# Two small attentions: two pairs of score banks, all scores issued before the first turned weights, score differences one tile ahead

### What is the reference?

```python
# first: _L0_xattn_ref (queries see keys 0..q of the same sequence), d = 32
scores = jnp.einsum('bhqd,bhqwd->bhqw', q, k_win)
e = jnp.exp(scores - m); probs = e / denom
ctx = jnp.einsum('bhqw,bhqwd->bhqd', probs, v_win)
x = x + ctx @ o_w.T + o_b
# second: _L0_attn_ref, d = 64
scores = jnp.einsum('bqhd,bkhd->bhqk', q, k) * SCALE
attn = jax.nn.softmax(scores, axis=-1)
out = jnp.einsum('bhqk,bkhd->bqhd', attn, v).reshape(b, s, H * DH)
x = x + out @ Wo + bo
```

### What was edited?

The scores of tiles 0 and 2 go to banks 0 and 1, those of tiles 1 and 3 to banks 2 and 3, so scores of tile t wait only for the reading of tile t-2. The transposed weights move from banks 2 and 3 to 6 and 7, and the four projections go to banks 0 to 3 once those are read. TensorE now issues the scores of all four tiles before the first transposes, in both attentions. VectorE does `soften` one tile further ahead of `weigh`; in the second attention the residuals come later, in the first they come partly earlier. ScalarE's order is the same.

```diff
+        score_bank = lambda t: 2 * (t % 2)
+        y_bank = lambda t: t
...
-                if t >= 1:
-                    pe.wait_ge(s_free if mask else shifted, t)
+                if t >= 2:
+                    pe.wait_ge(s_free if mask else shifted, t - 1)
...
-                        last = nc.tensor.matmul(bank(b)[:, hp * SQ:(hp + 1) * SQ], s.BQ[:, hp, 2 * t + b, :],
+                        last = nc.tensor.matmul(bank(score_bank(t) + b)[:, hp * SQ:(hp + 1) * SQ], s.BQ[:, hp, 2 * t + b, :],
...
             def values(t):
                 pe.wait_ge(p_ready, t + 1)
                 if t >= 1:
                     pe.wait_ge(pt_out, t)
+                elif queries:
+                    queries.tensor(pe, NT - 1)
...
-                if t >= 2:
-                    pe.wait_ge(x_done, t - 1)
-                linear_to_tokens(nc, bank(6 + t % 2), oT, t, s.w[w_out], 0, D, groups).then_inc(y_ps, 1)
+                pe.wait_ge(s_free if mask else shifted, 3 + t // 2)
+                linear_to_tokens(nc, bank(y_bank(t)), oT, t, s.w[w_out], 0, D, groups).then_inc(y_ps, 1)
...
-            if mask:
-                scores(0), scores(1), values(0), scores(2), context(0), values(1), scores(3), context(1)
-                values(2), project(0), context(2), values(3), project(1), context(3), project(2), project(3)
-            else:
-                scores(0)
-                for t in range(NT):
-                    if t + 1 < NT:
-                        scores(t + 1)
-                    if t >= 1:
-                        project(t - 1)
-                    values(t)
-                    context(t)
-                project(NT - 1)
+            scores(0), scores(1), scores(2), scores(3), values(0), context(0), values(1), context(1), project(0)
+            values(2), context(2), project(1), values(3), project(2), context(3), project(3)
...
             def soften(t):
                 if t >= 2:
-                    dve.wait_ge(exped, t - 1)
+                    dve.wait_ge(p_ready, t - 1)
...
-            soften(0)
-            for t in range(NT):
-                weigh(t)
-                if t + 1 < NT:
-                    soften(t + 1)
-                other(2)
-                if t >= 1 and not mask:
-                    residual(t - 1)
+            soften(0), soften(1), weigh(0), other(2), soften(2), weigh(1), other(2), soften(3), weigh(2), other(2)
+            residual(0), weigh(3), other(2), residual(1)
             if beside:
                 beside.finish(dve, ch)
-            if mask:
-                for t in range(NT - 1):
-                    residual(t)
+            residual(2)
```

More of the change, by code:

```diff
@@ L374, in values @@
                     pe.wait_ge(pt_out, t)
+                elif queries:
+                    queries.tensor(pe, NT - 1)
                 for hp in range(HP):
-                    last = nc.tensor.transpose(bank(2 + hp // 4)[:, hp % 4 * P:(hp % 4 + 1) * P],
+                    last = nc.tensor.transpose(bank(6 + hp // 4)[:, hp % 4 * P:(hp % 4 + 1) * P],
                                                pr[:, t % 2, hp, :, :].rearrange("p b k -> p (b k)"), s.ident[:])
@@ L420, in residual @@
                 dve.wait_ge(y_ps, t + 1)
-                nc.vector.tensor_tensor(s.X[:, t, :], bank(6 + t % 2), s.X[:, t, :], ALU.add).then_inc(x_done, 1)
+                nc.vector.tensor_tensor(s.X[:, t, :], bank(y_bank(t)), s.X[:, t, :], ALU.add).then_inc(x_done, 1)
                 dve.wait_ge(x_done, t + 1)
@@ L426, in soften @@
                 if t >= 2:
-                    dve.wait_ge(exped, t - 1)
+                    dve.wait_ge(p_ready, t - 1)
                 dve.wait_ge(s_ps, t + 1)
-                both = s.PS[:, 0:2, :].rearrange("p b (h k) -> p b h k", k=SQ)
+                both = s.PS[:, score_bank(t):score_bank(t) + 2, :].rearrange("p b (h k) -> p b h k", k=SQ)
                 if mask:
@@ L490, in _ @@
                 nc.scalar.copy(pT[:, t % 2].rearrange("p h n -> p (h n)"),
-                               s.PS[:, 2:4, :].rearrange("p b n -> p (b n)")).then_inc(pt_out, 1)
+                               s.PS[:, 6:8, :].rearrange("p b n -> p (b n)")).then_inc(pt_out, 1)
                 act.wait_ge(o_ps, t + 1)
```

### Where does the old version spend its time?

The page is one execution under the profiler, slowest core; times in us unless marked ns, Lnnn a source line. Parts: engine busy times, 40 slices in busy tenths (PEclk is TensorE's granted clock), DMA queues, the critical chain, the costliest instruction groups (busy, mean ns, idle before and its releaser), DMA issues. The chain is left out here.

```text
span 1492.4 us, 26863 instructions
## 1 busy us (share of the span) xinstructions
PE 1406.8 (94%) x11240; PEld 1060.4 (71%) x11240; DVE 738.1 (49%) x1369; ACT 519.3 (35%) x870; POOL 370.3 (25%) x228
## 2 busy tenths in 40 slices
PE   7989988899979999999999999999999999797997
PEld 6858774545457788888788888887888876333885
DVE  6669779789654323323322233233223332686754
ACT  3434222323121153333432533434324344332633
POOL 7120100000141322221322222213131311223941
PEclk9789969999999999999999999999999999899998
DMA  5411200102034121111111211111112015103000
GB/s 208 170 70 65 78 1 1 78 0 85 0 99 141 55 64 33 53 38 58 36 55 33 64 33 47 43 52 39 56 35 64 23 42 187 85 0 134 1 1 28
DMA packets 49574, 88.03 MB, mean 59 GB/s; under 512 B 28584, under 2 KB 41136, under 8 KB 46128
## 3 DMA queue, kind: packets, MB, share of 16 engines
q1 hardware_dynamic: 49456, 86.32, 16.7%
HBM read 76.61 MB, written 9.70 MB: 58 GB/s over the span
## 5 line engine op out<-in xcount | busy, mean ns | idle before, releaser
L1381 POOL TENSOR_TENSOR ctx_hi<-ctx_raw,one 128x1536 fp32r<-128x1536 f32 (+1 forms) x32 | 91.5, 2860 | 562.2 <-DMA ctx_raw<-in_ctx 319.1
L1571 ACT COPY ET<-PS 128x512 f32<-128x512 f32 (+1 forms) x224 | 129.6, 585 | 276.9 <-PE PS L1479 202.0
L1670 DVE TENSOR_SCALAR_CACHE_REDUCE E<-PS 128x384 f32<-128x384 f32 (+1 forms) x256 | 131.8, 571 | 182.5 <-PE PS L1456 180.5
L1639 DVE TENSOR_TENSOR V<-PS,vbias 128x512 f32<-128x512 f32 (+1 forms) x104 | 71.7, 690 | 192.6 <-PE PS L1423 192.5
L1423 PE MATMUL PS<-wv_lo,ctx_hi 128*128 128x512 f32 (+1 forms) x416 | 128.4, 409 | 0.0
L1423 PE MATMUL PS<-ctx_raw_r,wk_hi 128*128 128x384 f32 (+1 forms) x512 | 128.2, 355 | 0.0
L1578 ACT ACTIVATE E<-E,peak 128x1601 f32<-128x1601 f32 x64 | 103.5, 1623 | 66.9 <-DVE peak L1675 66.9
L1479 PE MATMUL PS<-ident,E 128*128 128x128 f32 (+1 forms) x832 | 122.9, 273 | 0.0
L1423 PE MATMUL PS<-ctx_hi,wk_hi 128*128 128x384 f32 (+1 forms) x512 | 120.6, 357 | 1.9 <-POOL ctx_raw_r L1384 1.9
L1423 PE MATMUL PS<-wv_hi,ctx_hi 128*128 128x512 f32 (+1 forms) x416 | 121.1, 413 | 0.9 <-ACT qT L1543 0.9
L1384 POOL TENSOR_TENSOR ctx_raw_r<-ctx_raw,ctx_hi 128x1536 fp32r<-128x1536 f32 (+1 forms) x32 | 117.0, 3656 | 2.5
(11 more groups left out here) (328 smaller groups left out, 2241.4 us busy)
## 6 DMA issues: line engine op xcount, KB each, us to landing
ctx_raw<-in_ctx SPq DMA_DIRECT2D x24, 768.0 KB, 4.3
ctx_raw<-in_ctx_first SPq DMA_DIRECT2D x8, 900.0 KB, 4.6
rel_scr<-rel_out SPq DMA_DIRECT2D x8, 640.0 KB, 3.6
fwk<-in_fwk SPq DMA_DIRECT2D x1, 4096.0 KB, 12.6
fwv<-in_fwv SPq DMA_DIRECT2D x1, 4096.0 KB, 12.0
corr<-rel_scr SPq DMA_DIRECT2D x64, 48.0 KB
p_scr<-E SPq DMA_DIRECT2D x16, 192.0 KB, 2.3
near<-p_scr SPq DMA_DIRECT2D x64, 48.0 KB
```

Of the source, the lines that this page charges most:

```text
L1381: nc.gpsimd.tensor_tensor(ctx_hi[r][:, :, 0:n], ctx_raw[r][:, :, 0:n], one[:].unsqueeze(1).broadcast_to([P, KC, n]), ALU.mult).then_inc(S[ ...
L1571: nc.scalar.copy(ET[0:n, j % ET_RING, :], src[0:n, :]).then_inc(S["et_out"], 1)
L1639: v.tensor_tensor(V[0:rows, at % V_RING, :], bank(4 + NUMBER[unit] % 2)[0:rows, :], vbias[0:rows, :], ALU.add).then_inc(S["v_out"], 1)
L1670: v.tensor_scalar(E[:, p, k0:k0 + n], bank(r)[:, 0:n], 1.0, None, ALU.mult, ALU.max, accum_out=tops[:, p, c:c + 1]).then_inc(S["s_out"], 1)
```

### How fast was the old version?

| what | value |
|---|---|
| median time (lowest, highest) | 1493.7 us (1493.62, 1497.41) |
| profiled execution: time, span | 1494.33 us, 1492.4 us |
| TensorE busy over the span | 1406.8 us (94%) |
| VectorE busy | 738.1 us (49%) |
| ScalarE busy | 519.3 us (35%) |
| first attention, stretch 50 to 104 us: TensorE, VectorE, ScalarE busy; granted clock | 45.08, 33.55, 19.98 us; 0.83 |
| second attention, stretch 185 to 258 us: TensorE, VectorE, ScalarE busy; granted clock | 63.15, 61.41, 17.80 us; 0.77 |

### What happened to the run time?

Run time stayed within half a per cent, down by 0.37%.

| | kernel before | kernel after |
|---|---|---|
| median (lowest, highest) of 20 executions | 1495.2 us (1492.8, 4070.77) | 1491.57 us (1481.5, 1794.88) |
| ratio after / before | | 0.9963, 95% interval 0.995 to 0.9975 |
| span of the profiled execution | 1492.4 us | 1489.9 us |
| TensorE, VectorE, ScalarE busy | 1406.8, 738.1, 519.3 us | 1405.2, 738.3, 518.9 us |

The ratio leaves out, for every kernel, executions more than 1.5% above its fastest (the 4070.77 and the 1794.88 here). The kernel became faster by 0.37% in this comparison, about 5.5 us (the two medians differ by 3.6). The forecast was 1499 us, slower by 5.

A forecast was written before the change was run, and what follows sets the result against it. The prediction took TensorE's projections to end the first attention and VectorE to end the second, with most scores at half clock: +7 - 2 = +5 us, 1499 us. Its range was 1485 to 1504 us in 8 of 10 cases.

The forecast's parts named there:

- two waits for scores, 8.7 us: Second attention: VectorE sets the end; scores issued ahead can remove its waits of 3.29 and 5.42 us if they run fast.
- slow scores eat most of that: Second attention: late transposes delay ScalarE's rounding share, VectorE waits some 4 us; 1 to 3 us of 8.7 are left.
- No long run of scores in these rows brings the clock back: Both attentions: most scores of tiles 1 to 3 were expected at half clock, 7.09 us per 32 matmuls instead of 3.68.
- the slow case: Scores mostly at half clock: the first attention loses 7 us, the second gains 2, sum +5 us, 1499 us.
- the first attention ends as before when all its scores are fast: First attention: with scores ending near 67.5 us at full clock, the stage was to end unchanged.
- The sum of the work behind the last scores: First attention: four tiles of transposes, copy, context and projection behind the last scores, plus the exposed last copy, 33 us.
- The other side, 1485 us: Gapless scores keep full clock: first attention unchanged, second gains 8.7 us; faster by over 0.3% was given 0.36.

### Why was the prediction wrong?

**What sets the time.** The change turns the scores of each small attention into one gapless run, and that run's length is set by the clock that it has a few microseconds after its start: 14.4 to 14.5 us at full speed, 25.1 to 26.0 when the clock falls in its first 3 us. Which of the two an execution gets is called its draw here. The stages follow. Five traces of the new first attention gave 49.50, 49.61 us (full) and 57.93, 58.97, 58.98 (half), against 51.88 and 52.48 of the old. The new second attention took 83.47, 83.48, 83.48 and 83.76 us at half and 75.58 at full, against 84.54, 84.64 and 84.79 of the old. So scores at full clock make the first attention 2.4 us and the second 9.2 us shorter than before; scores at half clock make the first 6 to 7 us longer (57.93 and 58.98 against 51.88) and the second still 1.3 shorter (83.47 against 84.79). The main cause of the measured gain, as far as the profiled execution shows it, is the first of these: the first attention's scores ran at full clock from end to end, 14.48 us where the four separate sets had taken 20.4 (3.75, 6.07, 6.93 and 3.68), and the stage went from 51.88 to 49.50 us. The second attention added 1.32 us in spite of half clock, and the projections between them 0.74; the draws of the other executions behind the 0.37% are not known.

**How much of it is the new order.** Every trace of the old order, two of the first attention and three of the second, has a fall of the clock among its scores; none shows it at full clock. So the 9.2 us compare full clock with half. An estimate for the second attention, from the scores alone: in the kernel before, each of VectorE's two waits holds 3.4 us of slow clock (scores in 7.09 us instead of 3.68), which takes out 3.29 of the first wait and 3.4 of the second; 84.79 less 6.7 is 78.1 us for the old order at full clock. By that, the order itself is worth about 2.5 us at full clock and 1.3 at half, and the rest of the 9.2 is the clock. No run shows that 78.1.

**Step by step.**
- VectorE sets the end of the second attention, and its two waits for scores, 8.7 us, can be removed: right for the waits. With the second attention alone changed and its scores at full clock, 1.09 us was left of them and the stage lost 9.2 us (84.79 to 75.58).
- In the second attention slow scores eat most of that, and VectorE then waits some 4 us for ScalarE's rounding: right in kind and in sum, forecast 1 to 3 us left, measured 1.32, with waits of 2.23 and 1.55 us for the rounding.
- The step that failed: "No long run of scores in these rows brings the clock back, so I expect most of tiles 1 to 3 at half clock." The first half holds: in no trace did the clock return inside one of the gapless runs, not in 25 us. The conclusion does not follow. A run that starts at full clock and is past its first 3 us does not lose it either: 14.48 us at full in the profiled execution, 14.40 to 14.48 in four more. The forecast treated half clock as the state of scores; it is a state that they keep. So the slow case (+7 in the first attention, -2 in the second) was priced about right, 57.93 to 58.98 us against 51.88 and 83.47 against 84.79, but it is one of two draws in each attention. The two traced executions with both at half clock took 1500.87 and 1504.79 us; among the 19 counted executions of the first comparison none exceeded 1497.1 us.
- That the first attention ends as before when all its scores are fast was off by 2.4 us. The sum of the work behind the last scores charged each of four tiles 2.2 us for the copy of the transposed weights and its waits, and 1.8 for the last copy. Measured were 1.10 us ahead of each of the first three contexts, nothing ahead of the last one, whose copy runs beside project(2), and 0.68 ahead of the last projection; the projections ended at 98.4, not 100.7 us, although the second transposes waited 2.91 us for VectorE and the clock fell meanwhile.
- The other side, 1485 us, took both runs as fast. Single executions reached 1481.5 and 1481.93 us with the highest mean clocks, 0.977 and 0.976. None of these was traced, so that both runs were fast in them is argued only.

**What the clock does at the edge.** Ahead of the first run TensorE stands idle 1.64 to 1.66 us (1.50 where dense work follows), ahead of the second 1.05, in all traces, and the outcome differs at equal idle. The Trainium skill, page "TensorE: Matmul & The Clock Gate", section "Part 1: The HAM clock gate", says that the clock is set by an activity counter that runs free of the kernel, so that the place of a transition varies between runs. The traces agree that the place varies: identical code fell at about 55 us in one execution and kept full clock until 72.6 in another. That such a counter is the reason, they do not show. The same section says that the slow clock is the default and that activity releases it. Here that does not hold for scores: TensorE was busy without a break for 25.10 us at half clock, and the clock returned only behind them, 6 us after the last score in one execution (right behind the second transposes) and 12 us after it in another (in the first projection). The measurement decides.

**What stays open.** How often each draw falls. With the first attention changed alone, seven of 12 executions lay above 1500 us, but of the whole change none of 19 in one comparison and three of 12 in another; there the ratio was 0.998 with an interval from 0.9956 to 1.0003, so the gain of the first comparison was not clearly met again. The times do not give the draws of the first attention in the whole change: with dense work added in the second attention, half clock in the first and full in the second gave 1498.93 us, 1491.8 without the 7.1 us of added work, and the reverse pair gave 1491.81 us in the profiled execution of the change. Nor is it shown what decides the draw. In the traces whose first attention begins with scores, old order and new, the clock fell inside the first 3 us where they began at 51.50 to 52.54 us and did not where they began at 52.55 to 52.87; that is eight executions and no test. The 1.66 us lost in the layer behind the second attention go with one more fall of the clock in the same code, from 366 to 370 us.

### What carries over to other kernels?

In this kernel attention scores kept TensorE busy and never brought its clock back while they ran without a gap. Such work should not stand in one long block behind a stage's edge without checking the clock there: the block keeps whichever clock it has after its first 3 us, here 14.5 or 25 us for the same instructions. Interleaving it with the transposes and contexts behind which the clock returned evens the times (the old first attention: 51.88 and 52.48 us, both with a fall among the scores; the new one: 49.5 to 59). Where a tuned kernel moves by half a per cent, see how single executions group and trace more than one, before a stage's length in one trace is taken for its length, and ask of a gain whether both traces had the same clock.

### What was unexpected?

- A gapless run of scores at 2.4 GHz keeps it for 14.5 us and at 1.2 GHz stays there for 25 us; which one differs between executions of identical code, behind the same idle of 1.05 to 1.66 us.
- The clock came back behind the scores at different work: in the first projection (about 89 us in the 1504.79 us execution), but in the execution with dense work in the second attention already at 83.9 us, right behind the second transposes and before any projection. Eight dense products between the edge and the scores were followed by full clock through all the scores in both traces that had them, one in each attention.
- An fp32 product of 128 by 128 by 512 leaves two records of 0.44 us; a tile's scores are 16 such products of 64 columns and show as x32, so the 32 matmuls that the description of the kernel gives a tile are records.
